# Cached keys stored with the head dimension outermost, and loaded page by page by SyncE

## The edit

The key cache is laid out in memory as [group and page, 128 features, 2 heads x 32 rows], so one page is 32 KB, 256 bytes for each of 128 partitions. SyncE reads the page numbers from SBUF into registers and issues one load per page: 16 for a sequence, 64 for a round. Scores read these tiles directly, as four-dimensional views. TensorE's turns of cached keys and ScalarE's copies of them are gone. GpSimd still gathers values, in rows of 1 KB. The score buffers of keys are released by `s_psum`, where `kv_used` released both before. Some buffers that shared memory with the old tile move to others.

```diff
-        kv = sb("kv", [P, BT, CH, 2 * GH * D])
-        kT = sb("kT", [P, 2, L])
+        kT = sb("kT", [P, BT, NPP, GH * PSIZE])
+        vv = sb("vv", [P, BT, CH, GH * D])
+        pages = sb("pages", [1, B * NPP], I32)
...
+            sp.dma_start(pages[:], t["pages"]).then_inc(s["pages_in"], 16)
+            sp.wait_ge(s["pages_in"], 16)
+
+            def load_keys(m, g, i, b, first=False):
+
+                if not first:
+                    sp.wait_ge(s["s_psum"], (m - 1) * PAIRS + GH * (b + 1))
+                    sp.sem_inc(s["sync_waits"], 1)
+                _, pgs = nc.values_load_multi_w_load_instructions(
+                    pages[:, bass.ds((i * BT + b) * NPP, NPP)], engines=[mybir.EngineType.SP], min_val=0, max_val=PAGES - 1,
+                    skip_runtime_bounds_check_because="the table holds pages of the cache")
+                for j, page in enumerate(pgs):
+                    sp.dma_start(kT[:, b, j, :], t["kT"][bass.ds(g * PAGES + page, 1)].rearrange("a p n -> (a p) n")
+                                 ).then_inc(s[f"kt_in{b}"], 16)
+
+            for b in range(2):
+                load_keys(0, 0, 0, b, True)
+            sp.wait_ge(s["w_lo_done"], 3 * HALVES)
+            for b in range(2, BT):
+                load_keys(0, 0, 0, b, True)
             sp.wait_ge(s["ropes_made"], 1)
...
-            def load_round(m, i, store=True, load=True, landing=()):
+            def load_round(m, i, kg, ki, store=True, load=True, landing=()):
...
                 load_deltas(m - 1)
                 for load_part, g, part in landing:
                     load_part(g, part)
+                for b in range(2) if kg is not None else ():
+                    load_keys(m - 1, kg, ki, b)
 
                 sp.wait_ge(s["multiplied"], 3 * m)
                 sp.sem_inc(s["sync_waits"], 1)
                 sp.dma_start(rope[:].rearrange("p f d -> p (f d)"), t["ropes"][:, bass.ds(i * (4 * D), 4 * D)]).then_inc(s["rope_in"], 16)
+                for b in range(2, BT) if kg is not None else ():
+                    load_keys(m - 1, kg, ki, b)
                 load_values(m - 1)
...
-            load_round(1, 1, store=False, load=False)
+            load_round(1, 1, None, None, store=False, load=False)
             sp.wait_ge(s["stream_in"], 16)
             load_stream(0, 0, True)
-            load_round(2, 2, store=False, load=False, landing=((load_output_weights, 0, 1),))
+            load_round(2, 2, 0, 1, store=False, load=False, landing=((load_output_weights, 0, 1),))
             with sp.Fori(3, TILES) as i:
-                load_round(i, i)
+                load_round(i, i, 0, i - 1)
             with sp.Fori(1, GROUPS) as g:
                 load_weights(g, 0)
-                load_round(g * TILES, 0, landing=((load_weights, g, 1), (load_weights, g, 2)))
-                load_round(g * TILES + 1, 1, landing=((load_output_weights, g, 0),))
-                load_round(g * TILES + 2, 2, landing=((load_output_weights, g, 1),))
+                load_round(g * TILES, 0, g - 1, TILES - 1, landing=((load_weights, g, 1), (load_weights, g, 2)))
+                load_round(g * TILES + 1, 1, g, 0, landing=((load_output_weights, g, 0),))
+                load_round(g * TILES + 2, 2, g, 1, landing=((load_output_weights, g, 1),))
                 with sp.Fori(3, TILES) as i:
-                    load_round(g * TILES + i, i)
+                    load_round(g * TILES + i, i, g, i - 1)
...
-                        po.indirect_dma_start(out=kv[:, b, c, :], out_offset=None, in_=t["kv"],
+                        po.indirect_dma_start(out=vv[:, b, c, :], out_offset=None, in_=t["v"],
...
-            def keys(n, i):
-
-                act.wait_ge(s["kt_psum"], n * PAIRS + (i + 1))
-                nc.scalar.copy(kT[:, i % 2, :], bank(KT)).then_inc(s["kt_sb"], 1)
...
-            def keys(n, i):
-
-                b, h = divmod(i, GH)
-                if h == 0:
-                    pe.wait_ge(s[f"kv_in{b}"], (n + 1) * (16 * CH))
-                pe.wait_ge(s["kt_sb"], n * PAIRS + i)
-                for c in range(CH):
-                    ins = nc.tensor.transpose(bank(KT)[:, P * c:P * (c + 1)], kv[:, b, c, D * h:D * (h + 1)], ident[:])
-                ins.then_inc(s["kt_psum"], 1)
...
+                if h == 0:
+                    pe.wait_ge(s[f"kv_in{b}"], (n + 1) * (16 * CH))
...
-                        pe.wait_ge(s["kt_sb"], n * PAIRS + (i + 1))
+                        if h == 0:
+                            pe.wait_ge(s[f"kt_in{b}"], (n + 1) * (16 * NPP))
                         pe.wait_ge(s["s_done"], n * PAIRS + i)
-                        mm(bank(SC), qT[:, h, b, :], kT[:, i % 2, :], start=True, stop=True)
+                        mm(bank(SC).rearrange("p (j k) -> p j k", j=NPP), qT[:, h, b, :], kT[:, b, :, PSIZE * h:PSIZE * (h + 1)],
+                           start=True, stop=True)
...
-        "kv": np.concatenate([cache(L0_cond_k_cache), cache(L0_cond_v_cache)], axis=2).reshape(GROUPS * PAGES * PSIZE, -1),
+        "v": cache(L0_cond_v_cache).reshape(GROUPS * PAGES * PSIZE, -1),
+        "kT": np.asarray(L0_cond_k_cache).reshape(PAGES, PSIZE, GROUPS, GH, D).transpose(2, 0, 4, 3, 1).reshape(GROUPS * PAGES, D, -1),
+        "pages": table.reshape(1, -1),
```

More of the change, by code:

```diff
@@ L139, in bank @@
             return psum[:, 512 * b:512 * b + n]
-        SC, PT, KT, O, MA, MB = 0, 2, 4, 5, 6, 7
+        SC, PT, O, MA, MB = 0, 2, 5, 6, 7
         names = """consts_in params_in big_in rows_ready tabs_in xt_in w_in w1_in w2_in wo_in vnew_in wq_loaded
@@ L145, in build @@
             pool_waits vector_waits sync_waits kv_in0 kv_in1 kv_in2 kv_in3 kv_used0 kv_used1 kv_used2 kv_used3 zeroed
-            rows_now_in0 rows_now_in1 rows_now_in2 rows_now_in3 mix_in rows_v angles
-            kt_psum kt_sb s_psum s_done p_sb pt_psum pt_sb pv_done o_sb ot_psum ot_sb
+            rows_now_in0 rows_now_in1 rows_now_in2 rows_now_in3 kt_in0 kt_in1 kt_in2 kt_in3 pages_in mix_in rows_v angles
+            s_psum s_done p_sb pt_psum pt_sb pv_done o_sb ot_psum ot_sb
             qt_psum qt_sb_a qt_sb_v kn_psum kn_sb proj_psum raw_a raw_v v_sb crossed multiplied
@@ L159, in build @@
         wo_stage = stage[:].rearrange("p (h n) -> p h n", h=QH // WO_PARTS)
-        w_stages = [w_stage, wq_in[:].bitcast(F32).rearrange("p (k n) -> p k n", k=KC), kv[:, 1]]
-        ropes = kv[:, BT // 2:BT].rearrange("p b c (f d) -> p (b c) f d", f=4)
-        x2T, x3, x3T, y = (kv[:, j] for j in range(4))
+        w_stages = [w_stage, wq_in[:].bitcast(F32).rearrange("p (k n) -> p k n", k=KC),
+                    kT[:, 2:4].rearrange("p b j n -> p (b j n)").rearrange("p (k n) -> p k n", k=KC)]
+        ropes = vv[:].rearrange("p b c n -> p (b c n)").rearrange("p (t f d) -> p t f d", t=TILES, f=4)
+        kT_tiles, vv_tiles = (b[:].rearrange(pat).rearrange("p (h t n) -> p h t n", h=2, t=WAVE)
+                              for b, pat in ((kT, "p b j n -> p (b j n)"), (vv, "p b c n -> p (b c n)")))
+        x2T, x3, x3T, y = kT_tiles[:, 0], kT_tiles[:, 1], vv_tiles[:, 0], vv_tiles[:, 1]
         x2T = x2T.rearrange("p t (k n) -> p t k n", k=KC)
@@ L186, in _ @@
             sp.dma_start(cols[:], t["c_cols"]).then_inc(s["params_in"], 16)
-            sp.dma_start(kT[:, 0, 0:B * CH].bitcast(I32), t["tbl_rep"]).then_inc(s["params_in"], 16)
+            sp.dma_start(pT[:, 0, 0:B * CH].bitcast(I32), t["tbl_rep"]).then_inc(s["params_in"], 16)
             sp.dma_start(small[:, 0, :].bitcast(I32), t["len_rep"]).then_inc(s["params_in"], 16)
@@ L299, in _ @@
             load_deltas(ROUNDS - 1)
+            for b in range(BT):
+                load_keys(ROUNDS - 1, GROUPS - 1, TILES - 1, b)
             load_values(ROUNDS - 1)
@@ L349, in gather @@
                     if first:
-                        if b == 1:
+                        if b == 0:
                             for part in range(3):
@@ L357, in gather @@
                                                  ALU.subtract).then_inc(s["w_lo_done"], HALVES)
-                            po.wait_ge(s["w_lo_done"], 3 * HALVES)
-                        elif b == 2:
                             inverse_root(1)
@@ L468, in _ @@
             take_queries(0)
-            keys(0, 0)
             take_new_keys(0)
@@ L473, in round_ @@
                 for i in range(PAIRS + 2):
-                    if i + 1 < PAIRS:
-                        keys(n, i + 1)
                     if 1 <= i <= PAIRS:
@@ L508, in round_ @@
                     take_queries(n + 1)
-                    keys(n + 1, 0)
                     take_new_keys(n + 1)
@@ L553, in _ @@
             v.wait_ge(s["params_in"], 16 * 8)
-            tbl = kT[:, 0, 0:B * CH].bitcast(I32)
-            row_f = kT[:, 1, 0:B * CH]
+            tbl = pT[:, 0, 0:B * CH].bitcast(I32)
+            row_f = pT[:, 1, 0:B * CH]
             chained(nc.vector.tensor_scalar(row_f, tbl, float(PSIZE), cols[:, 0:1], ALU.mult, ALU.add))
@@ L927, in values @@
```

(4 more changed lines are left out.)

## The computation

```python
k_cache, v_cache: (64 pages, 32 rows, 8 heads, 128)   # block_table: 16 pages per sequence
q = rope(rmsnorm(x @ Wq.T));  k = rope(rmsnorm(x @ Wk.T));  v = x @ Wv.T     # 32 and 8 heads of 128
kc = k_cache[block_table].reshape(B, 512, 8, 128);  vc = v_cache[block_table].reshape(B, 512, 8, 128)
scores = einsum('bqhd,bkhd->bhqk', q, concat(kc, k)) / sqrt(128)             # cached keys masked by length
o = einsum('bhqk,bkhd->bqhd', softmax(scores), concat(vc, v))
x = x + o @ Wo.T
x = x + x @ weights[condition]                 # per sequence, along the tokens
x = x + x @ (weight + dequantized deltas).T + bias
x = x + (x @ B_sel.T) @ A_sel.T                # one adapter of rank 16 per sequence
```

## The kernel as it stood

| | |
|---|---|
| measured time, median of 3 runs | 1480.42 us (1479.55 to 1480.92) |
| span of the profiled execution | 1477.4 us |
| TensorE matmul busy | 1401.6 us (95%) |
| TensorE weight load busy | 1141.6 us (77%) |
| VectorE, ScalarE, GpSimd busy | 799.7, 766.7, 688.8 us |
| queue of GpSimd's gathers | 41,216 packets, 134.38 MB, 30.0% of 16 engines' span |
| queue of SyncE's transfers | 41,664 packets, 103.50 MB, 20.2% of 16 engines' span |

### Its profile

One profiled execution on the slowest core, in us unless ns is written; L12 is line 12 of the kernel. 1 busy time (PEld: TensorE's weight loads), 2 busy tenths in 40 slices (PEclk: granted clock), 3 DMA queues, 4 the chain that ended last, 5 costly groups with the idle time before them and its releaser, 6 DMA issues.

```text
span 1477.4 us, 27429 instructions
## 1 busy us (share of the span) xinstructions
PE 1401.6 (95%) x8626; PEld 1141.6 (77%) x8626; DVE 799.7 (54%) x1522; ACT 766.7 (52%) x1978; POOL 688.8 (47%) x721
## 2 busy tenths in 40 slices
PE   2799999999999999999999999999999999999798
PEld 1578888887878888887878887887887888888664
DVE  7665455556565554456565544556665455555322
ACT  2465555555565555455565554556665545555311
POOL 6355444445544444555444444554444455544400
PEclk9899999999999999999999999999999999999899
DMA  6654444466554444566554455545554555444411
GB/s 252 232 187 135 146 143 147 152 220 214 175 150 145 145 150 154 173 202 197 168 165 143 153 160 174 174 163 185 178 174 147 166 174 173 126 140 139 138 36 57
DMA packets 82920, 238.27 MB, mean 161 GB/s; under 512 B 14848, under 2 KB 19584, under 8 KB 77472
## 3 DMA queue, kind: packets, MB, share of 16 engines
q0 software_dynamic: 41216, 134.38, 30.0%
q1 hardware_dynamic: 41664, 103.50, 20.2%
HBM read 221.05 MB, written 14.68 MB: 160 GB/s over the span
## 4 chain that ended last, share of the span: by engine, by line
PE 72%; issue 7%; POOL 7%; ACT 5%; DMA 4%; DVE 2%; POOLq 0%; ACTq 0%; DVEq 0%
PE psum L931 11%; PE psum L948 11%; PE psum L918 7%; PE psum L885 6%; PE psum L875 6%; PE psum L873 6%; POOL kv_sb L373 6%; PE psum L874 6%; PE psum L980 4%; DMA kv_sb<-kv,rows_now_sb 4%; PE psum L982 4%; PE psum L981 4%; ACT qrope_sb L444 2%; PE psum L1024 2%; PE psum L949 2%
## 5 line engine op out<-in xcount | busy, mean ns | idle before, releaser
L373 POOL DMA_INDIRECT kv_sb<-kv,rows_now_sb x512 | 570.1, 1113 | 228.2 <-issue 123.7
L713 DVE CUSTOM_DVE_ANT_0 sc_sb<-psum,mask_sb 128x544 f32<-128x544 f32 x256 | 185.4, 724 | 296.8 <-PE psum L949 285.6
L481 ACT COPY pT_sb<-psum 128x640 f32<-128x640 f32 x256 | 177.7, 694 | 218.7 <-PE psum L918 216.8
L931 PE MATMUL psum<-kv_sb,pT_sb 128*128 128x128 f32 x2048 | 273.9, 277 | 1.6 <-ACT pT_sb L481 1.6
L948 PE MATMUL psum<-kT_sb,qT_sb 128*128 128x512 f32 x512 | 263.5, 596 | 9.0 <-DVE bias_sb L713 9.0
L460 ACT COPY kT_sb<-psum 128x512 f32<-128x512 f32 x256 | 149.8, 585 | 219.9 <-PE psum L885 211.6
L931 PEld LDWEIGHTS psum<-kv_sb,pT_sb 128*128 128x128 f32 x2048 | 249.0, 192 | 8.1 <-ACT pT_sb L481 8.1
L487 ACT ACTIVATE probs_sb<-sc_sb,bias_sb 128x544 f32<-128x544 f32 x256 | 193.2, 755 | 54.7 <-DVE bias_sb L713 54.5
L341 POOL TENSOR_SCALAR varr_sb<-ssq_sb 128x10 f32<-128x10 f32 x32 | 7.2, 225 | 454.1 <-ACT qrope_sb L444 454.1
L949 PEld LDWEIGHTS psum<-kT_new_sb,qT_sb 128*128 128x128 f32 x512 | 97.6, 191 | 122.9 <-issue 122.9
L918 PE MATMUL psum<-ident_sb,probs_sb 128*128 128x128 f32 x1280 | 189.6, 279 | 0.0
(11 more groups left out here) (118 smaller groups left out, 1951.7 us busy)
## 6 DMA issues: line engine op xcount, KB each, us to landing
wq_in_sb<-wq SPq DMA_DIRECT2D x32, 1024.0 KB, 6.6
stage_sb<-wqkv SPq DMA_DIRECT2D x10, 1024.0 KB, 6.0
x_in_sb<-xT SPq DMA_DIRECT2D x32, 256.0 KB, 3.3
kv_sb<-kv,rows_now_sb POOLq DMA_INDIRECT x512, 5.2
stage_sb<-wo SPq DMA_DIRECT2D x8, 1024.0 KB, 5.1
acc_sb<-stream SPq DMA_DIRECT2D x32, 256.0 KB, 3.1
stream<-acc_sb SPq DMA_DIRECT2D x32, 256.0 KB, 2.8
rope_sb<-ropes SPq DMA_DIRECT2D x31, 256.0 KB
```

Of the source, the lines that this page charges most:

```text
L373: po.indirect_dma_start(out=kv[:, b, c, :], out_offset=None, in_=t["kv"], in_offset=bass.IndirectOffsetOnAxis(ap=rows_now[:, b, c:c + 1], ...
L481: nc.scalar.copy(pT[:, j % 2, :], psum[:, 512 * PT:512 * PT + PCOLS]).then_inc(s["pt_sb"], 1)
L713: nc.vector.tensor_tensor_reduce(out=sc[:, i % 2, :], in0=psum[:, 512 * SC:512 * SC + KEYS], in1=mask[:, i // GH % 2, :], scale=-SCALE, sc ...
L931: ins = mm(bank(O)[:, D * (j % HALF):D * (j % HALF + 1)], pT[:, j % 2, P * c:P * (c + 1)], vals, start=(c == 0), stop=(c == CH))
```

## Timing with the edit

New time over old: 1.1983, so slower.

The changed kernel takes 1774.12 us (median of 4 runs, 1774.05 to 1774.61) against 1480.22 us (4 runs, 1479.55 to 1480.92). The ratio is 1.1983, with a 95% interval of 1.1969 to 1.1997. Its profiled execution has a span of 1771.8 us, 294.4 us more than the 1477.4 us of before.

The account below looks back on a forecast made before the run. TensorE bounds the kernel before the change, 95% busy at 42.1 us a round; then SyncE sets 42.2 + 6.4 = 48.6 us, 6.5 us more, 32 × 6.5 = 208 us in all. Predicted 1,690 us, range 1,440 to 1,930.

Parts of the forecast that it names:

- SyncE takes over from TensorE: SyncE's queue, 37 to 45 us a round before register work, sets the round once it passes TensorE's 38.5 us.
- a page costs 0.66 us with all its register work: On SyncE's queue, each of 64 page loads a round takes an estimated 0.66 us, 42.2 us a round.
- other issues 6.4 us: On SyncE's queue each round: v_new issues 2.4 us, wait between storing and reloading acc 2.5 us, single issues some 1.5 us.
- 32 rounds x 6.5 us = 208 us more: Over the whole kernel, SyncE's 48.6 us a round is 6.5 us more than now, 208 us in all.
- key loads held behind weight loads at group changes: On SyncE's queue at three group changes, key loads behind weight loads may add some time; no size given.
- without SyncE's limit the kernel would take about 1,360 to 1,370 us: TensorE alone, freed of the key turns, needs about 38.5 us a round, so the kernel takes about 1,360 us.
- The strongest way to the other side: A page under 0.5 us all told keeps SyncE under TensorE's 38.5 us; about 1,370 us; faster had chance 0.2.

## Looking back

### Why the prediction was right in direction and range, and short by 84 us

The main cause of the slowdown is the time that SyncE needs to issue. It gives out 64 page loads a round one after another, each 0.53 us with its register work, plus four table reads of about 1 us. With its other issues that makes a round of 47.5 us, where the kernel before took 42.1 us and TensorE, freed of the turns, needs 39.4 us. Issuing one load for 16 pages (without the page table, with the same bytes in the same pieces) took the kernel to 1438.07 us, with rounds of those 39.4 us. Halving the bytes of each load and keeping all 64 made it 2039.94 us, as the issue itself grew from 0.33 to 0.47 us. So neither the bytes nor the 256-byte pieces set the time.

- Forecast: SyncE takes over from TensorE as the engine that sets the round. Right. In two ordinary rounds, those without weight loads, SyncE waited 4.3 us of 95, and TensorE waited 239.2 us over the span for the new values that stand last in SyncE's line.
- Forecast: a page costs 0.66 us with all its register work, 42.2 us a round, and other issues 6.4 us; 48.6 us in sum. Measured: 64 pages and four table reads take 38.8 us (1.48 + 17.97 + 1.44 + 17.94, with what stands ahead of each block), and the rest 8.7 us. Two errors that partly cancel; the sum is 1.1 us off.
- Forecast: 32 rounds x 6.5 us = 208 us more, and key loads held behind weight loads at group changes "may add some". This is the step that failed: the term was named and not sized. An ordinary round took 5.4 us more, 129.1 us in 24 of them; at that rate all 31 intervals between new-value loads give 167 us. The six intervals with weight loads took 135.8 us more, some 104 us beyond that rate, and with those weight loads moved to ScalarE's queue the kernel took 1670.12 us, 104 us less. The start and the first interval, which the forecast did not name, took another 41.6 us more. At the start a wait of 11.3 us for the page table and 64 key loads stand ahead of the store of the rope factors, which went from 42.01 to 62.46 us; in the first interval 64 key loads stand behind a wait of 10.7 us for the buffer of the output weights.
- Forecast: without SyncE's limit the kernel would take about 1,360 to 1,370 us. Not borne out. With one load for 16 pages it took 1438.07 us. An ordinary round fell by 2.7 us and not by 3.5; most of the difference seems to be that TensorE then waited 0.9 us a round for the normalised outputs (28.4 us in 32 waits, 7.9 us in all before). Most of the rest is the three group changes, where keys still stood behind weights: 55.0 us each, and 44.7 us before.
- The strongest way to the other side was a page under 0.5 us, with about 1,370 us. With the page table left out and all addresses fixed when the program is built, a page took 0.475 us and ordinary rounds 39 to 42 us, and the kernel still took 1535.85 us. The condition was priced for ordinary rounds alone: the start took 13.8 us more than before the change, the first interval 14.0 us more, and the group changes 67.4 to 69.9 us each, against 44.7.

On issuing, the Trainium skill ("DMA: Bandwidth & Descriptors", section "Issuing engines are not separate DMA queues") says that the time a sequencer takes to start a DMA is usually small relative to the DMA itself. For a load of 32 KB here it was not small: issuing took 0.53 us a load with its register work and set the round, while the engines needed about 0.14 us for its packets, an estimate from the run with half pages, which took 137 us less of all 16 engines for 1,984 half pages. The same page (section "Specifications") asks for 512 bytes at least for full rate. No run here shows that the 256-byte pieces set the time, since halving their number made it longer.

### What to carry to other kernels

Before work moves to a queue, add up what that queue already does in a round, and price each new issue with its register instructions: 64 issues of 0.53 us are 34 us of a round of 42. One issue for many pieces can turn the outcome round, as the 1438.07 us show. A wait inside an in-order queue is free only as long as the queue has slack and nothing that is needed soon stands behind it. Once the queue is full, every such wait (for a buffer, for a store that is read back) adds to the round, and each deserves its own line in the sum. And an engine that is 95% busy can give back less than the work taken off it, here 2.7 us of 3.5 a round, when some of that work was filling waits.

### What the runs showed of the hardware that I had not expected

- The issue time of a load on SyncE depends on its form more than on its size: 0.33 us for a page over 128 partitions with its address in a register, 0.47 us for half of it over 64 partitions, 0.43 us for the whole page at a fixed address, and 0.38 us (median) for 16 pages in one load, 512 KB over 128 partitions. Why is open.
- When the queue runs without a stop and TensorE waits, its clock falls as well. After a wait of 5.95 us for the new values, 512-column matmuls start 0.43 us apart (the 1.2 GHz level), and 0.23 us apart (2.4 GHz) some microseconds later; over two ordinary rounds the granted clock was 0.93, where it was 1.00 before the change. No run shows that this cost time, as TensorE waits for SyncE in these rounds anyway.
